# Turning the incidence by transfers and re-ordering small steps in a hypergraph block

## The chip, the cores and the metric

The kernel runs on one core of a Trainium2 chip. The metric is the device time of one execution in microseconds (us), as the median of several runs. The engines are TensorE (PE in the profile, with PEld for its weight loads), VectorE (DVE), ScalarE (ACT), GpSimd (POOL) and SyncE (SP), whose queue here issues every transfer.

## The reference

128 graphs of 128 nodes, 256 input features, 512 hidden ones. In each graph the nonzero pattern of `adj` is the incidence H, and the first row of `adj` holds the weights w.

```python
def hypergraph_conv(x, adj, W, b):
    H = (adj != 0)
    w = adj.reshape(N, -1)[:, :C]
    xw = einsum('ncd,hd->nch', x, W)
    Dn = 1 / einsum('nce,ne->nc', H, w)       # 0 where the sum is 0
    Be = 1 / H.sum(axis=1)
    m = Be[:, :, None] * einsum('nce,nch->neh', H, xw)
    return Dn[:, :, None] * einsum('nce,neh->nch', H, m) + b

h = relu(hypergraph_conv(x, adj, W1, b1))
h = layer_norm(h, gamma, beta)
y = hypergraph_conv(h, adj, W2, b2) + x
out = layernorm(x + y)
```

## The kernel before

The graphs are worked in 32 groups of four. Every engine has its program written out by hand, with one `iteration` per group; iterations 2 to 27 run in a loop of two, the others are written out. Engines meet only at semaphores (`wait(...)` and `.then_inc(...)`), so the order of the calls within an engine's `iteration` is the order in which it works.

Per group the small matrix A = D^-1 H B^-1 H^T (128x128 for each graph) is made first, and both convolutions are products with it. The work on one group is spread over several iterations. Iteration g holds:

- for group g+3: `incidence` on VectorE makes the bf16 pattern `inc_bf` from `adj_sb`; `turn_incidence` on TensorE turns it (four 128x128 products with the identity, into the bank `ps_adj`), and `copy_inc_t` on ScalarE copies it to `inc_t_bf`;
- for group g+2: `sums` on TensorE gives the edge and node sums, `read_sums` and `inverses` on VectorE make `inv` (B^-1 in its first half) and `d_inv`; SP sends `d_inv` to memory and back, spread over all partitions (`spread_d_inv`). GpSimd splits the inverse into bf16 parts (`split_inverses`) and weighs the turned incidence with the high part (`weigh_high`); ScalarE weighs it with the two rests (`weigh_edges`);
- for group g+1: `square_incidence` on TensorE makes H B^-1 H^T from the three weighted copies, `scale_at` on VectorE gives `at_sb`, and `make_u` multiplies x with it;
- for group g: `hidden` (first weights), then on ScalarE `h_block` (relu), `h_high` and `square`; on VectorE `h_low`; GpSimd adds the squares of the four hidden blocks in `add_pair` twice and `add_squares`; `turn_squares` on TensorE turns the result; `second` multiplies by the second weights into `ps_v`;
- for group g-1: VectorE takes the sum of squares, the mean and the variance (`sum_squares`, `h_means`, `h_variances`), GpSimd the power -1/2 (`h_scale`), VectorE scales the rows (`v_rows`), ScalarE and VectorE split them (`v_high`, `low_v`), TensorE mixes them (`mix`), VectorE adds the residual and takes the moments (`z_rows`, `z_moments`, `z_variances`), GpSimd takes the power -1/2 (`z_scale`), VectorE makes the shift (`z_shifts`);
- for group g-2: ScalarE writes the normalised output (`normalise`), SP stores it.

GpSimd's order in an iteration is: `residual`, `h_scale`, `residual`, `split_inverses`, `weigh_high`, `add_pair` twice, `add_squares`, `z_scale`, `edge_columns`, `low_at`. `weigh_high` is one instruction, the line

```python
nc.gpsimd.tensor_tensor(edge_inc[:, p, 0], inc_t_bf[:, p],
                        inv[:, 0:G4].unsqueeze(2).broadcast_to([P, G4, P]), ALU.mult
                        ).then_inc(edge_high_ready, 1)
```

The large products are made in parts (`_hi`, `_lo`), three products for one.

Of the kernel before, what the change touches and what calls it, by code (L numbers as in the profile page):

```python
# [11 lines left out]
P = 128  # L12
# [4 lines left out]
def hypergraph_block(nc, x, adj, w1, b1, gamma, beta, w2, b2, out):  # L17
# [11 lines left out]
    with ctx:  # L29
# [60 lines left out]
        inc_bf = sb("inc_bf", [P, G4, P], BF16)  # L90
# [32 lines left out]
        last_q = ps_adj[:, 0:G4]  # L123
# [12 lines left out]
        d_all_in = [sem(f"d_all_in{p}") for p in range(2)]  # L136

# [34 lines left out]
        first_inc_ready = sem("first_inc_ready")  # L172
        inc_t_ready = sem("inc_t_ready")
# [80 lines left out]

        def whole(k, off, i):
# [11 lines left out]
        def sums_of_squares(k, off):  # L267
            if isinstance(k, int) and grp(k, off) == GROUPS - 1:
                return last_q
            return q_sum  # L270
# [17 lines left out]
        def _(sp):  # L288
# [16 lines left out]

            def store(k, off):
# [21 lines left out]
            def iteration(k, off, first, last):  # L328
                g = grp(k, off)
                if exists(k, off + 4):  # L330
# [3 lines left out]
                if exists(k, off + 2):  # L334
                    spread_d_inv(k, off + 2)
                    wait(sp, u_done, DB * (g + 1))
# [19 lines left out]
        def _(pool):  # L356
# [54 lines left out]
            def weigh_high(k, off):  # L411
                g, p = grp(k, off), off % 2
                wait(pool, inc_t_ready, g + 1)
# [84 lines left out]
            def iteration(k, off, first, last):  # L498
# [27 lines left out]
        def _(act):  # L526
# [20 lines left out]
            def copy_inc_t(k, off):  # L547
# [4 lines left out]
                if isinstance(k, int) and g == 0:  # L552
                    last.then_inc(first_inc_ready, 1)
                if not in_parts(k, off):
                    last = nc.scalar.activation(whole(k, off, 0), turned_inc(k, off)[:, 0:256].bitcast(BF16), ACT.Copy)
# [20 lines left out]
            def weigh_edges(k, off):  # L576
                g, p = grp(k, off), off % 2
                wait(act, inc_t_ready, g + 1)
# [7 lines left out]
                else:  # L586
                    wait(act, inv_ready, g + 1)
# [33 lines left out]
            def first_iteration(k, off):  # L621
# [24 lines left out]
                copy_inc_t(k, off + 3)  # L646
# [17 lines left out]
            def iteration(k, off, first, last):  # L664
# [19 lines left out]
                if exists(k, off + 3):  # L684
                    copy_inc_t(k, off + 3)
# [9 lines left out]
        def _(dve):  # L695
            def incidence(k, off):
                g, p = grp(k, off), off % 2
                wait(dve, adj_in[p], loads(k, off))
                wait(dve, inc_turned, g)
                wait(dve, sums_done, g)  # L700
                nc.vector.tensor_scalar(inc_bf[:, :, :], adj_sb[:, p], 0.0, None, ALU.not_equal
# [13 lines left out]
            def inverses(k, off):  # L715
                g = grp(k, off)
                wait(dve, sums_read, g + 1)
                nc.vector.tensor_scalar(safe[:, :], sums8, TINY, None, ALU.max).then_inc(sums_safe, 1)
# [585 lines left out]
```

## Time and profile before

| | |
|---|---|
| median of 3 runs | 546.9 us (546.65 to 547.58) |
| the profiled execution | 544.6 us, its span 542.8 us |
| TensorE busy | 529.0 us, 97% of the span |
| VectorE, ScalarE, GpSimd busy | 442.7, 442.2, 443.7 us, 82%, 81% and 82% |
| bytes moved | 51.86 MB, mean 96 GB/s |
| granted TensorE clock | 0.994 of full speed over the span |

The span runs from the first to the last instruction. Busy shares are means over the span; of an engine that waits, the table of waits says for whom, and the timelines say when. In a timeline row the first number is the start and the second the time taken, both in us; x4 says that four like instructions are merged in the row; the bracket gives the idle time ahead of it and what ended it.

### The profile page before, as it was taken

The numbers are of one execution on the slowest core, as the hardware profiler recorded it, in microseconds if no ns is written. First come the engines' busy times: TensorE is split into PE (matmuls) and PEld (weight loads), VectorE is DVE, ScalarE is ACT, GpSimd is POOL, SyncE is SP. The second block draws the span as 40 slices with busy tenths as digits, with TensorE's granted clock in tenths as the row PEclk, the third lists the DMA queues.
The fourth block names the chain that finished last, engine by engine and source line by source line (L and its number), as shares of the span: only waits on it lengthen the run. The fifth ranks groups of instructions, "written<-read, shape, count | busy, mean of one in ns | idle before, by whom it ended". The sixth has DMA issues, their size and how long they took to land. (4 is left out here: it accounts for less than half of the span.)

```text
span 542.8 us, 14054 instructions
## 1 busy us (share of the span) xinstructions
PE 529.0 (97%) x4130; PEld 494.0 (91%) x4130; DVE 442.7 (82%) x1050; ACT 442.2 (81%) x816; POOL 443.7 (82%) x487
## 2 busy tenths in 40 slices
PE   8899999999999999999999999999999999999993
PEld 7699999999999999999999999999999999999982
DVE  4667898878889788889878889888888978878886
ACT  4848998888988888889888899888888988887751
POOL 4568888889888888988888988888988888888553
PEclk9989999999999999999999999999999999999998
DMA  8124343234243234244234444324424413323112
GB/s 251 55 79 100 97 118 79 78 114 116 78 116 100 63 108 116 77 116 113 57 101 116 100 93 116 86 71 114 116 77 116 98 65 109 97 74 85 40 39 79
DMA packets 60777, 51.86 MB, mean 96 GB/s; under 512 B 6484, under 2 KB 56408, under 8 KB 60760
## 3 DMA queue, kind: packets, MB, share of 16 engines
q1 hardware_dynamic: 60760, 51.65, 34.8%
q8 instruction: 8, 0.13, 0.1%
q14 instruction: 9, 0.07, 0.0%
HBM read 34.80 MB, written 16.84 MB: 95 GB/s over the span
## 5 line engine op out<-in xcount | busy, mean ns | idle before, releaser
L1122 PE MATMUL ps_v<-w_hi,h_hi 128*128 128x258 f32 x512 | 135.5, 286 | 0.0
L1122 PE MATMUL ps_v<-w_lo,h_hi 128*128 128x256 f32 x512 | 133.1, 283 | 0.0
L532 ACT ACTIVATE h_sb<-hid,b_col 128x512 f32<-128x512 f32 x128 | 87.3, 683 | 48.8 <-PE hid L1082 48.7
L423 POOL TENSOR_TENSOR sq_pair<-h_sq 128x512 f32<-128x512 f32 x63 | 98.6, 1584 | 32.2 <-ACT h_sq L545 32.2
L1122 PE MATMUL ps_v<-w_hi,h_lo 128*128 128x258 f32 x512 | 105.6, 288 | 0.0
L1082 PE MATMUL hid<-u_hi,w_hi 128*128 128x512 f32 x256 | 102.9, 402 | 0.0
L1082 PE MATMUL hid<-u_hi,w_lo 128*128 128x512 f32 x256 | 99.8, 390 | 0.0
L1122 PEld LDWEIGHTS ps_v<-w_hi,h_hi 128*128 128x128 f32 x512 | 98.2, 192 | 0.1
L1122 PEld LDWEIGHTS ps_v<-w_lo,h_hi 128*128 128x128 f32 x512 | 97.0, 189 | 0.0
L599 ACT ACTIVATE out_sb<-z_sb,z_shift,z_rstd 128x256 f32<-128x256 f32 x120 | 62.5, 590 | 36.9 <-DVE z_shift L817 36.9
L751 DVE TENSOR_TENSOR h_lo<-h_sb,h_hi 128x1024 fp32r<-128x1024 f32 x64 | 86.2, 1346 | 4.2 <-ACT h_hi L540 4.1
L374 POOL TENSOR_TENSOR xb_sb<-x_sb,b_half 128x512 f32<-128x512 f32 x64 | 82.8, 1295 | 0.0
L1122 PEld LDWEIGHTS ps_v<-w_hi,h_lo 128*128 128x128 f32 x512 | 79.6, 191 | 0.1
L1082 PE MATMUL hid<-u_lo,w_hi 128*128 128x512 f32 x256 | 78.9, 389 | 0.0
L584 ACT ACTIVATE edge_inc<-inc_t_bf,inv_rest 128x128 bf16<-128x128 bf16 x232 | 70.9, 399 | 0.0
L540 ACT ACTIVATE h_hi<-h_sb 128x1024 fp32r<-128x1024 f32 x64 | 67.4, 1053 | 1.0
L545 ACT ACTIVATE h_sq<-h_sb 128x1024 f32<-128x1024 f32 x64 | 63.8, 1045 | 0.0
L1056 PE MATMUL hid<-at_sb,x_sb 128*128 128x128 f32 x496 | 60.5, 275 | 0.0
L1056 PEld LDWEIGHTS hid<-at_sb,x_sb 128*128 128x128 f32 x496 | 58.1, 192 | 0.0
L1082 PEld LDWEIGHTS hid<-u_lo,w_hi 128*128 128x128 f32 x256 | 48.1, 188 | 10.3 <-DVE u_lo L744 0.2
L787 DVE SCALAR_TENSOR_TENSOR v_sb<-ps_v,h_rstd,t_all 128x256 f32<-128x256 f32 x128 | 55.5, 476 | 1.5 <-issue 0.3
L1082 PEld LDWEIGHTS hid<-u_hi,w_hi 128*128 128x128 f32 x256 | 48.0, 188 | 9.4 <-ACT h_sb L532 0.4
(142 smaller groups left out, 1123.5 us busy)
## 6 DMA issues: line engine op xcount, KB each, us to landing
x_sb<-in_x SPq DMA_DIRECT2D x32, 512.0 KB, 6.1
out<-out_sb SPq DMA_DIRECT2D x30, 512.0 KB, 2.9
adj_sb<-in_adj SPq DMA_DIRECT2D x32, 256.0 KB, 6.1
d_inv_all<-d_inv_rows SPq DMA_DIRECT2D x30, 256.0 KB, 5.2
w_rows<-in_L_gnn_W SPq DMA_DIRECT2D x2, 512.0 KB, 5.5
out<-out_sb SPq DMA_DIRECT2D x3, 256.0 KB, 2.1
d_inv_rows<-d_inv SPq DMA_DIRECT2D x30, 2.0 KB, 1.4
gamma_all<-in_L_gnn_gamma SPq DMA_DIRECT2D x1, 256.0 KB, 6.8
```

The lines of the kernel that those rows point to most:

```text
L374: nc.gpsimd.tensor_tensor(xb_sb[:, p, 2 * q:2 * q + 2], x_sb[:, p, 2 * q:2 * q + 2], b2_half[:, :, :], ALU.add).then_inc(xb_ready, 1)
L423: nc.gpsimd.tensor_tensor(sq_pair[:, i], h_sq[:, 2 * i], h_sq[:, 2 * i + 1], ALU.add).then_inc(pair_ready, 1)
L532: nc.scalar.activation(h_sb[:, hb], ps_hid[hb % 2][:, :], ACT.Relu, bias=b1_col[:, hb:hb + 1]).then_inc(h_ready, 1)
L540: nc.scalar.activation(h_hi[:, two], h_sb[:, two], ACT.Copy).then_inc(h_hi_ready, 1)
L545: nc.scalar.activation(h_sq[:, two], h_sb[:, two], ACT.Square).then_inc(sq_ready, 1)
L584: last = nc.scalar.activation(edge_inc[:, p, part, j], inc_t_bf[:, p, j], ACT.Copy, scale=inv_rest[:, part - 1, j:j + 1])
L599: nc.scalar.activation(out_sb[:, p, b], z_sb[:, b], ACT.Identity, scale=z_rstd[:, p, b:b + 1], bias=z_shift[:, p, b:b + 1]).then_inc(out_r ...
L751: nc.vector.tensor_tensor(h_lo[:, two], h_sb[:, two], h_hi[:, two].bitcast(F32), ALU.subtract).then_inc(h_lo_ready, 1)
L787: nc.vector.scalar_tensor_tensor(v_sb[:, b], ps_v[:, b, 0:d_in], h_rstd[:, b:b + 1], t_all[:, :], ALU.mult, ALU.add).then_inc(v_ready, 1)
L1056: last = nc.tensor.matmul(u_bank(k, off, db)[:, j * P:(j + 1) * P], x_sb[:, p, j, db * P:(db + 1) * P], at_sb[:, p, j], start=True, stop=True)
L1082: last = nc.tensor.matmul(acc[:, :], w[:, db, cols], u[:, db], start=(i == 0), stop=(i == len(terms) - 1))
L1122: last = nc.tensor.matmul(ps_v[:, b, 0:n], h[:, hb, nodes_b], w[:, hb, 0:n], start=(piece == 0 and i == 0), stop=(piece == 2 and i == 1))
```

## The change

`inc_bf` gets two buffers, one for even and one for odd groups. From group 3 on, the incidence is no longer turned on TensorE and copied by ScalarE: SP issues four transposing transfers of 128x128 bf16 (32 KB) from `inc_bf` to `inc_t_bf`, one per graph, behind `spread_d_inv` and ahead of the next load of x. Groups 0 to 2 are still turned on TensorE. On VectorE the inverses of group g+2 are made between the steps of the variance of group g-1, and d_inv, which now also waits for the incidence of group g+3 and for the square of the incidence, stands behind `incidence`. On GpSimd `weigh_high` moves from ahead of the two `add_pair` to behind `add_squares`. On ScalarE `h_block` 2 and 3 move ahead of `h_high` 0 and `v_high` 1. The last group's squares are turned by four products and summed on VectorE, as those of the other groups are, where before TensorE multiplied them with a column of ones; in the last iteration `z_variances` of the previous group moves behind `v_rows`. The first iteration's order is adapted.

```diff
-        inc_bf = sb("inc_bf", [P, G4, P], BF16)
+        inc_bf = sb("inc_bf", [P, 2, G4, P], BF16)
...
+        def wait_inc_t(eng, k, off):
+            if by_dma(k, off):
+
+                wait(eng, inc_t_in[off % 2], 16 * G4 * (k + off // 2 - (1 - off % 2)))
+            else:
+                wait(eng, inc_t_ready, grp(k, off) + 1)
...
+            def turn_incidence(k, off):
+
+                p = off % 2
+                for j in range(G4):
+                    sp.dma_start(inc_t_bf[:, p, j], inc_bf[:, p, j], transpose=True).then_inc(inc_t_in[p], 16)
...
                 if exists(k, off + 2):
                     spread_d_inv(k, off + 2)
+                    if exists(k, off + 3) and not first:
+                        turn_incidence(k, off + 3)
                     wait(sp, u_done, DB * (g + 1))
...
                     split_inverses(k, off + 2)
-                    weigh_high(k, off + 2)
                 add_pair(k, off, 0)
                 add_pair(k, off, 1)
                 add_squares(k, off)
+                if exists(k, off + 2):
+                    weigh_high(k, off + 2)
                 z_scale(k, off - 1, (0, 1))
...
                 v_high(k, off - 1, 0)
+                h_block(k, off, 2)
                 h_high(k, off, 0)
-                h_block(k, off, 2)
+                h_block(k, off, 3)
                 v_high(k, off - 1, 1)
-                h_block(k, off, 3)
                 h_high(k, off, 1)
                 square(k, off, 0)
                 square(k, off, 1)
                 u_high(k, off + 1, 0)
-                if exists(k, off + 3):
-                    copy_inc_t(k, off + 3)
...
                 sum_squares(k, off - 1)
-                h_means(k, off - 1, (0, 1))
-                h_variances(k, off - 1, (0, 1))
+                h_mean_of(k, off - 1, both)
+                if inverted:
+                    read_sums(k, off + 2)
+                h_mean_square(k, off - 1, both)
+                if inverted:
+                    safe_sums(k, off + 2)
+                h_raw_of(k, off - 1, both)
+                if inverted:
+                    invert(k, off + 2)
+                h_var_of(k, off - 1, both)
                 if exists(k, off + 3):
                     incidence(k, off + 3)
+                if inverted:
+                    invert_degrees(k, off + 2)
                 scale_at(k, off + 1)
                 v_rows(k, off - 1, 0)
-                if exists(k, off + 2):
-                    read_sums(k, off + 2)
                 v_rows(k, off - 1, 1)
-                if exists(k, off + 2):
-                    inverses(k, off + 2)
...
                 make_u(k, off + 1, 1)
-                if exists(k, off + 3):
-                    turn_incidence(k, off + 3)
                 second(k, off, 0, (0,))
```

GpSimd's order in the loop's second iteration before the change, from the last step of `split_inverses` to the second of `z_scale` (`edge_inc` is `weigh_high`, `sq_pair` an `add_pair`, `sq_all` `add_squares`):

```order
L408 TENSOR_TENSOR inv_rest<-inv_rest,inv_bf 128x4 [waits inv_split]
L415 TENSOR_TENSOR edge_inc<-inc_t_bf,inv 128x512 [waits s_done,inc_t_ready]
L222 ISA
L423 TENSOR_TENSOR sq_pair<-h_sq 128x512 [waits sq_all_ready,sq_ready]
L222 REGISTER_ALU
L423 TENSOR_TENSOR sq_pair<-h_sq 128x512 [waits sq_all_ready,sq_ready]
L432 TENSOR_TENSOR sq_all<-sq_pair 128x512 [waits sq_turned,pair_ready]
L222 REGISTER_ALU
L445 TENSOR_TENSOR z_var<-z_mv,eps 128x4 [waits out_ready,z_mv_ready]
L448 TENSOR_TENSOR z_rstd<-z_var,minus_half 128x4 [waits z_eps]
```

The same place in the changed kernel:

```order
L434 TENSOR_TENSOR inv_rest<-inv_rest,inv_bf 128x4 [waits inv_split]
L223 ISA
L449 TENSOR_TENSOR sq_pair<-h_sq 128x512 [waits sq_all_ready,sq_ready]
L223 REGISTER_ALU
L449 TENSOR_TENSOR sq_pair<-h_sq 128x512 [waits sq_all_ready,sq_ready]
L458 TENSOR_TENSOR sq_all<-sq_pair 128x512 [waits sq_turned,pair_ready]
L223 ISA
L441 TENSOR_TENSOR edge_inc<-inc_t_bf,inv 128x512 [waits s_done,inc_t_in1]
L223 REGISTER_ALU
L471 TENSOR_TENSOR z_var<-z_mv,eps 128x4 [waits out_ready,z_mv_ready]
L474 TENSOR_TENSOR z_rstd<-z_var,minus_half 128x4 [waits z_eps]
```

`edge_inc` has moved from between the split and the pairs to between the sum of the pairs and `z_var`; it now waits for the transfers' semaphore.

VectorE's order in the loop's second iteration of the changed kernel, from `z_shifts` to the variance (`ps_v<-ps_y` is `read_sums`, `ps_v<-ps_v` the sum of squares). Before, the rows of `ps_v<-ps_y`, `safe` and `inv` stood behind `at_sb`, between and behind the rows of `v_sb`:

```order
L870 SCALAR_TENSOR_TENSOR z_shift<-z_mv,z_rstd 128x4 [waits z_rstd_ready]
L801 TENSOR_REDUCE ps_v<-ps_v 128x4 [waits sq_turned]
L223 REGISTER_ALU
L807 TENSOR_SCALAR h_mean<-ps_v 128x4 [waits sq_turned,v_done]
L741 TENSOR_REDUCE ps_v<-ps_y 128x8 [waits d_inv_ready,sums_done]
L813 TENSOR_TENSOR mean_sq<-ps_v,h_mean 128x4 [waits h_mean_ready]
L747 TENSOR_SCALAR safe<-ps_v 128x8 [waits sums_read]
L820 SCALAR_TENSOR_TENSOR ps_v<-ps_v,mean_sq 128x4 [waits q_summed,mean_sq_ready]
L754 RECIPROCAL inv<-safe 128x8 [waits edge_high_ready,edge_inc_ready,sums_safe]
L826 TENSOR_SCALAR h_var<-ps_v 128x4 [waits h_raw_ready]
```

Three of the inverses' four steps have moved in between the variance's steps; the fourth, `d_inv`, follows the incidence.

## Rows read from the trace of the kernel before

**Rows 1.** The page's section 1: busy time, share and instructions of each engine.
```profile
PE 529.0 (97%) x4130; PEld 494.0 (91%) x4130; DVE 442.7 (82%) x1050; ACT 442.2 (81%) x816; POOL 443.7 (82%) x487
```

**Rows 2.** Timeline of TensorE, iteration 13, make_u to the second product of second.
```profile
234.68 1.95 PE L1056 MATMUL hid<-at_sb,x_sb 128*128 128x128 f32 x16
236.46 0.39 PE L1000 MATMUL ps_adj<-ident_bf,inc_bf 128*128 128x128 bf16 x4
...
236.86 0.28 PE L1122 MATMUL ps_v<-w_lo,h_hi 128*128 128x256 f32 x1
```

**Rows 3.** Timeline of TensorE, iteration 29, the same place, without turning.
```profile
492.29 1.95 PE L1056 MATMUL hid<-at_sb,x_sb 128*128 128x128 f32 x16
...
494.20 0.28 PE L1122 MATMUL ps_v<-w_lo,h_hi 128*128 128x256 f32 x1
```

**Rows 4.** Waits: who waited for whom, us in total, times, longest.
```profile
DVE z_shift L817 <- POOL z_rstd L448: 50.8, 30, 1.7
...
POOL sq_pair L423 <- ACT h_sq L545: 32.2, 32, 5.1
...
DVE ps_v L757 <- PE ps_v L1091: 10.1, 29, 0.7
```

**Rows 5.** Timeline of GpSimd, iteration 13.
```profile
226.31 1.02 POOL L448 TENSOR_TENSOR z_rstd<-z_var,minus_half 128x4 f32<-128x4 f32 x1
...
229.92 1.21 POOL L438 TENSOR_TENSOR h_rstd<-h_var,minus_half 128x4 f32<-128x4 f32 x1
...
233.30 0.20 POOL L406 TENSOR_TENSOR inv_bf<-inv,ones_sq 128x4 bf16<-128x4 f32 x1 [0.90 <-DVE inv L722]
...
235.46 1.04 POOL L415 TENSOR_TENSOR edge_inc<-inc_t_bf,inv 128x512 bf16<-128x512 bf16 x1
237.44 3.16 POOL L423 TENSOR_TENSOR sq_pair<-h_sq 128x512 f32<-128x512 f32 x2 [0.94 <-ACT h_sq L545]
240.68 1.29 POOL L432 TENSOR_TENSOR sq_all<-sq_pair 128x512 f32<-128x512 f32 x1
...
242.27 1.02 POOL L448 TENSOR_TENSOR z_rstd<-z_var,minus_half 128x4 f32<-128x4 f32 x1
```

**Rows 6.** Timeline of ScalarE, iteration 13.
```profile
232.07 0.63 ACT L568 ACTIVATE v_hi<-v_sb 128x512 fp32r<-128x512 f32 x1
...
235.35 1.06 ACT L540 ACTIVATE h_hi<-h_sb 128x1024 fp32r<-128x1024 f32 x1
236.32 1.99 ACT L545 ACTIVATE h_sq<-h_sb 128x1024 f32<-128x1024 f32 x2
```

**Rows 7.** Timeline of VectorE, iteration 13.
```profile
227.75 0.70 DVE L757 TENSOR_REDUCE ps_v<-ps_v 128x4 f32<-128x512 f32 x1 [0.23 <-PE ps_v L1091]
...
229.14 0.16 DVE L779 TENSOR_SCALAR h_var<-ps_v 128x4 f32<-128x4 f32 x1
229.42 0.83 DVE L701 TENSOR_SCALAR inc_bf<-adj_sb 128x512 bf16<-128x512 f32 x1
...
231.16 0.87 DVE L787 SCALAR_TENSOR_TENSOR v_sb<-ps_v,h_rstd,t_all 128x256 f32<-128x256 f32 x2
...
236.97 1.21 DVE L751 TENSOR_TENSOR h_lo<-h_sb,h_hi 128x1024 fp32r<-128x1024 f32 x1
```

**Rows 8.** Timeline of GpSimd, z_rstd on either side of iteration 29.
```profile
483.66 1.02 POOL L448 TENSOR_TENSOR z_rstd<-z_var,minus_half 128x4 f32<-128x4 f32 x1
...
499.57 1.02 POOL L448 TENSOR_TENSOR z_rstd<-z_var,minus_half 128x4 f32<-128x4 f32 x1
```

**Rows 9.** One line's instructions (edge_inc on GpSimd): ns min/median/max, first, last start.
```profile
L415 POOL TENSOR_TENSOR edge_inc<-inc_t_bf,inv x29: 1040/1042/1542, 42.1 to 492.8; 128x512 bf16<-128x512 bf16 x29
```

**Rows 10.** DMA issues: count, KB each, median us from issue to landing.
```profile
d_inv_all<-d_inv_rows SPq DMA_DIRECT2D x30, 256.0 KB, 5.2
...
d_inv_rows<-d_inv SPq DMA_DIRECT2D x30, 2.0 KB, 1.4
```

**Rows 11.** Timeline of SP's queue, iteration 13.
```profile
234.90 0.33 SPq L303 DMA_DIRECT2D d_inv_all<-d_inv_rows  x1
```

**Rows 12.** Groups by line, TensorE: busy us, mean ns of one.
```profile
L1099 PE MATMUL ps_adj<-ones_sq,sq_all 128*128 128x1 f32 x8 | 1.1, 253 | 0.0
```

More of the change, by code:

```diff
@@ L329, in iteration @@
                 g = grp(k, off)
-                if exists(k, off + 4):
+                if first:
+                    load_adj(k, off + 4)
+                    load_adj(k, off + 5)
+                    turn_incidence(k, off + 3)
+                elif exists(k, off + 4) and not (isinstance(k, int) and g == 1):
                     load_adj(k, off + 4)
@@ L586, in weigh_edges @@
                 else:
+                    act.wait_ge(inc_t_ready, g + 1)
                     wait(act, inv_ready, g + 1)
@@ L885, in first_iteration @@
                 scale_at(k, off + 1)
+                incidence(k, off + 3)
                 h_low(k, off, 0)
@@ L892, in first_iteration @@
                 h_low(k, off, 1)
-                incidence(k, off + 3)
                 read_sums(k, off + 2)
@@ L993, in turn_incidence @@
                 wait(pe, inc_ready, g + 1)
-                if isinstance(k, int) and g in (2, 3):
+                if g == 2:
                     pe.wait_ge(at_ready, 2)
-                    wait(pe, inc_t_ready, g)
-                else:
-                    wait(pe, at_ready, g - 1)
                 for j in range(G4):
-                    last = nc.tensor.transpose(turned_inc(k, off)[:, j * 64:(j + 1) * 64].bitcast(BF16), inc_bf[:, j],
+                    last = nc.tensor.transpose(turned_inc(k, off)[:, j * 64:(j + 1) * 64].bitcast(BF16), inc_bf[:, off % 2, j],
                                                ident_bf[:, :])
@@ L1007, in sums @@
                     pe.wait_ge(first_inc_ready, 1)
+                elif isinstance(k, int) and g == 2:
+                    pe.wait_ge(third_inc_ready, 1)
                 else:
-                    wait(pe, inc_t_ready, g + 1)
+                    wait_inc_t(pe, k, off)
                 if isinstance(k, int) and g == 3:
@@ L1037, in square_incidence @@
                     pe.wait_ge(u_lo_ready, 2)
-                elif exists(k, off + 1) and not (isinstance(k, int) and g == 0):
-                    wait(pe, inc_t_ready, g + 2)
+                elif isinstance(k, int) and g == 2:
+                    pe.wait_ge(inc_t_ready, 3)
                 for j in range(G4):
@@ L1088, in turn_squares @@
                 wait(pe, sq_all_ready, g + 1)
-                turned = ps_v[:, :, 512 - P:512]
+                if not exists(k, off + 1):
+                    wait(pe, at_ready, g + 1)
+                turned = turned_squares(k, off)
                 for j in range(G4):
                     last = nc.tensor.transpose(turned[:, j], sq_all[:, j * P:(j + 1) * P], ident[:, :])
-                last.then_inc(sq_turned, 1)
-            def sum_last_squares():
-                pe.wait_ge(sq_all_ready, GROUPS)
-                pe.wait_ge(at_ready, GROUPS)
-                for j in range(G4):
-                    last = nc.tensor.matmul(last_q[:, j:j + 1], sq_all[:, j * P:(j + 1) * P], ones_sq[:, 0:1],
-                                            start=True, stop=True)
                 last.then_inc(sq_turned, 1)
```

95 lines of the change are left out of this document (59 added, 36 removed).

## The prediction

> **What bounds the kernel now.** I read the page's busy shares first: TensorE is busy 97% of the span [rows 1], so the easy reading is that matmul time is all there is. The timeline of TensorE in mid-kernel agrees: products of one iteration follow each other without a gap. The iteration's period comes from two rows 16 iterations apart (make_u of group 13 and of group 29 begin at 234.68 and 492.29 us): 257.61 / 16 = 16.10 us [rows 2, 3].
>
> The table of waits then shows that the other engines wait on each other in a pattern, not on TensorE alone: VectorE waits 50.8 us for GpSimd's z_rstd (30 times, 1.7 each), GpSimd 32.2 us for ScalarE's squares, and after z_shift VectorE waits only 10.1 us, 29 times, for TensorE's turned squares, about 0.35 us each [rows 4]. That last number is what a second ring has to spare. I followed it through the timelines of GpSimd, ScalarE and VectorE over one iteration:
>
> - z_rstd ends at 227.33; GpSimd goes on with group_w, at_lo and xb_sb and ends h_rstd at 231.13, 3.80 later [rows 5]. VectorE's own way to the same point (z_shift, sum of squares at 227.75, the variance, incidence, scaling) is done just as v_sb begins at 231.16 [rows 7].
> - v_hi starts on ScalarE at 232.07, 0.91 after v_sb. From there ScalarE runs back to back to the squares at 236.32, of which the first is over about half way through their 1.99 [rows 6].
> - GpSimd, which had waited 0.94 for that, adds the pairs from 237.44, the sum of the pairs from 240.68, and ends z_rstd at 243.29 [rows 5].
>
> From z_rstd to z_rstd that is 243.29 - 227.33 = 15.96 us. In iteration 29, where TensorE has no incidence to turn, it is 500.59 - 484.68 = 15.91 [rows 8]. So this ring takes 15.9 to 16.1 us by itself, against TensorE's 16.10. Both are bounds. Anything added on the ring lengthens the period almost one for one; anything taken from TensorE alone gives next to nothing.
>
> **The change part by part.**
>
> *Incidence turned by transfers.* Four bf16 products leave TensorE in each of 29 passes. From the start of make_u to the second product of `second` it is 236.86 - 234.68 = 2.18 with them and 494.20 - 492.29 = 1.91 without [rows 2, 3]. 0.27 a pass, 29 x 0.27 = 7.8 us at most: TensorE's own period falls to 15.83. Since the ring stands at 16.0, I count 0.1 of each 0.27 as reachable at best, and nothing once the ring is longer. ScalarE's copy of the turned incidence stood behind the squares, off the ring, and its removal is worth nothing here.
>
> The four transposing transfers are issued by SP behind d_inv_all and ahead of the next load of x. The trace has no such transfer. The first can be issued at about 235.2 (d_inv_all at 234.90 plus 0.33 of issue) [rows 11]; the products that read its result are the sums at the head of the next iteration, 16.7 us after this one's by the sum below, so there is room of some 11 to 12 us. The nearest rows are d_inv_rows, 2 KB in 1.4 us, and d_inv_all, 256 KB in 5.2 us, issue to landing [rows 10]. Four in a row at 1.4 take 5.6 us, at 5.2 they take 20.8. Each of them moves 32 KB, nearer to the small one, so I take them as hidden. Without that cover they cost what they exceed the room by, in 28 or 29 iterations.
>
> The Trainium skill (VectorE: DVE Perf Modes, section The three transpose paths) lists 390 ns for a 128x128 bf16 transpose on TensorE and 1309 ns for the crossbar transfer, and its rules advise TensorE where a PSUM destination will do. By that page four transfers are an estimated 5.2 us, which would fit in the room; by its advice the move is a loss only if that room is missing.
>
> *Inverses between the variance's steps.* Read, guard, reciprocal and the degrees' product now stand ahead of v_sb on VectorE, where before they stood between and behind the v_sb rows. The same four instructions are issued, so nothing is removed, but they are moved onto VectorE's stretch between z_shift and v_sb. The variance's small steps wait for each other (h_var starts 1.39 after the sum of squares although the steps are short), so three of the four fall into those gaps; the fourth, with a wait on the incidence just written, costs 0.1 to 0.3. That stretch runs beside GpSimd's 3.80, so I add 0.05 to the ring (bounds 0 and 0.3) [rows 5, 7]. On the good side GpSimd's split of the inverses, which waited 0.90 [rows 5], comes earlier. It then only waits longer for the squares.
>
> *B^-1's high part behind the squares.* This is the term that decides. Before, `edge_inc` on GpSimd (1.04 at 235.46) was over by 236.50, while GpSimd had still to wait 0.94 for the squares [rows 5]: it cost nothing on the ring. Now it stands between the sum of the pairs and z_scale. z_rstd comes later by its whole length, then z_shift, the sum of squares, h_rstd, v_sb, v_hi and the next squares. Its rows: 29 times, 1.04 at least, median 1.04, 1.54 at most [rows 9]. In the new place VectorE runs operations with a PSUM input or stands still, so I take 1.04 and keep 1.54 for the range.
>
> *What the ring gets back.* The two pairs take 3.16, while one addition of the same shape (sq_all) takes 1.29: 0.58 too long. The first pair starts at 237.44 beside VectorE's h_lo, which runs from 236.97 to 238.18, 0.56 after its input h_hi was ready at 236.41 [rows 5, 6, 7]. With edge_inc gone from GpSimd just there, VectorE's stretch ahead of h_lo runs freer, and h_lo is over earlier relative to the squares. I take 0.35 of the 0.58 (bounds 0 and 0.58).
>
> GpSimd shares its way to SBUF with VectorE when VectorE reads two SBUF inputs, says the Trainium skill (GPSIMD Engine Reference, section Specifications). The trace agrees with it: the two pairs at 3.16 beside h_lo are what it would give; by the page alone one could hope for the full 0.58, by the row h_lo still overlaps the first pair.
>
> *Start and end.* The last group's squares are turned by four products and summed on VectorE in place of eight one-column products (1.1 us busy) [rows 12]. I take 0.3 off the end, bounds 0 and 0.6. Waits of the first iteration: none added that the rows price, 0.
>
> **The sum.** New ring: 16.0 + 1.04 - 0.35 + 0.05 = 16.74 us, TensorE at 15.83 now has about 0.9 of idle in it. Against 16.10 that is +0.64, in 29 iterations +18.6 us, less 0.3: +18.3. On the profiled execution's own 544.6 that gives 562.9; the median of the runs is 546.9, 2.3 above it, so I predict 565 us, 3.3% slower.
>
> Likeliest case's range. Short end: ring 15.9 + 1.04 - 0.58 = 16.36, +0.26 x 29 = +7.5, less 0.6: 554. Long end: 16.1 + 1.04 + 0.3 = 17.44, +1.34 x 29 = +39; the middle of the bounds on the contended terms (edge_inc 1.04 to 1.54 in half of the iterations) ends at about +32: 579. So the likeliest case has 554 to 579 for itself.
>
> **The rivals.**
>
> *Only TensorE binds; the change does what it takes away (faster).* Then all 7.8 us come back: 546.9 - 7.8 = 539. For it speak 97% and the gapless products [rows 1, 2]. It needs the ring to be at or under 15.83 with 1.04 more in it, so 1.2 us of it must vanish; the pairs hold 0.58 at most. The point that decides is whether the ring has 1.2 us to spare; the only spare time seen in it is the 0.35 us that VectorE waits for the turned squares after z_shift [rows 4], which speaks against. Chance 0.12.
>
> *Gains and losses cancel.* The ring shortens as far as the bounds allow and half of edge_inc's time is hidden under z_mv's own lateness: period 16.0 to 16.2, 544 to 550. Against it: z_mv is ready before the pairs' sum ends, else z_rstd would not follow it at once (242.27 after 240.68 + 1.29) [rows 5]. Chance 0.06, half of it within 0.2% or faster.
>
> *The transfers come late (slower still).* At 3.5 us each, one after the other, four take 14, some 2.3 over the room: 28 x 2.3 = +64 on top, 629. At 5.2 it would be far more. For it: they queue behind d_inv_all on the same queue, 5.2 us to land [rows 10]. Chance 0.06.
>
> *Likeliest, the ring lengthened by edge_inc, as summed.* Chance 0.76.
>
> **How the numbers follow.** The range 548 to 587 holds the likeliest case with its long edge and most of the cancelling one; it leaves out the faster rival (0.12), the late transfers but for small ones, and a little of each edge, together 0.2. 0.2% (1.1 us) is about what a measurement of this kernel can tell from no change: faster 0.14, same 0.03, slower 0.83.
>
> **What would show it.** In the profile after: TensorE's busy share falls to about 94%, with idle at the head of each iteration; iteration period near 16.7; GpSimd's wait for the squares grows from about 1.1 to 3 us or more per iteration; VectorE's wait for z_rstd grows from 1.7 by about 1, and its wait for the turned squares disappears; the transposes land within 11 us of the first issue. Wrong if the period is under 16.1 (the ring was not a ring), if edge_inc there takes under 0.5 us, or if the sums wait for the transfers.

## The result and the profile after

The changed kernel takes 569.75 us (median of 4 runs, 569.66 to 570.75) against 546.77 us (4 runs, 544.42 to 547.58): ratio 1.0448, 95% interval 1.0415 to 1.048. It is slower by 4.5%; 565 was predicted, with 548 to 587 as the range.

Section 1 of the page, as [rows 1]:

```profile
PE 540.7 (95%) x4010; PEld 488.2 (86%) x4010; DVE 428.9 (75%) x1051; ACT 424.4 (75%) x787; POOL 403.8 (71%) x487
```

There are 120 products fewer on TensorE (x4130 to x4010), and it is no longer busy all the time: 95% for 97%. Every engine idles more. The period comes from two z_shifts 27 iterations apart in VectorE's timeline:

```profile
47.99 0.17 DVE L870 SCALAR_TENSOR_TENSOR z_shift<-z_mv,z_rstd 128x4 f32<-128x4 f32 x1 [2.73 <-POOL z_rstd L474]
...
509.75 0.16 DVE L870 SCALAR_TENSOR_TENSOR z_shift<-z_mv,z_rstd 128x4 f32<-128x4 f32 x1 [2.72 <-POOL z_rstd L474]
```

(509.75 - 47.99) / 27 = 17.10 us, against 16.10. The first of them is 2.0 us earlier than before (49.99). 27 periods of 1.00 less those 2.0 are 25.0 us, by which the second of them is late (484.71 before); the two profiled executions, 570.75 and 544.63, differ by 26.1. So nearly all of the loss is in the period, and a little of it is given back by the start.

The table of waits, as [rows 4] (us in total, times, longest):

```profile
POOL sq_pair L449 <- ACT h_sq L572: 128.5, 32, 5.3
DVE z_shift L870 <- POOL z_rstd L474: 79.6, 30, 2.7
ACT out_sb L628 <- DVE z_shift L870: 75.4, 31, 5.6
...
DVE h_lo L795 <- ACT h_hi L567: 26.9, 32, 1.2
ACT v_hi L596 <- DVE v_sb L840: 25.5, 30, 1.0
...
PE ps_y L1085 <- POOL group_w L406: 11.7, 28, 0.4
```

GpSimd waits four times as long for the squares (32.2 before), VectorE's wait for z_rstd has grown from 1.7 to 2.7 an iteration, and its wait for the turned squares is gone. Two waits have come up: VectorE's h_lo for h_hi, nearly 0.9 us in each iteration (4.1 us in all before), and a small one of the sums for group_w.

GpSimd's timeline over one iteration, as [rows 5] (start, us, and in brackets the idle time ahead and what ended it):

```profile
235.14 1.02 POOL L474 TENSOR_TENSOR z_rstd<-z_var,minus_half 128x4 f32<-128x4 f32 x1
...
238.75 1.20 POOL L464 TENSOR_TENSOR h_rstd<-h_var,minus_half 128x4 f32<-128x4 f32 x1
...
246.50 3.04 POOL L449 TENSOR_TENSOR sq_pair<-h_sq 128x512 f32<-128x512 f32 x2 [3.81 <-ACT h_sq L572]
249.62 1.29 POOL L458 TENSOR_TENSOR sq_all<-sq_pair 128x512 f32<-128x512 f32 x1
250.87 1.04 POOL L441 TENSOR_TENSOR edge_inc<-inc_t_bf,inv 128x512 bf16<-128x512 bf16 x1
251.87 0.20 POOL L471 TENSOR_TENSOR z_var<-z_mv,eps 128x4 f32<-128x4 f32 x1
252.21 1.02 POOL L474 TENSOR_TENSOR z_rstd<-z_var,minus_half 128x4 f32<-128x4 f32 x1
```

z_rstd ends at 236.16 and at 253.23: a ring of 17.07 us, with edge_inc in it. VectorE's timeline of the same iteration, as [rows 7]:

```profile
237.99 1.08 DVE L730 TENSOR_SCALAR inc_bf<-adj_sb 128x512 bf16<-128x512 f32 x1 [0.17 <-issue]
239.10 0.16 DVE L763 SCALAR_TENSOR_TENSOR d_inv<-ps_v,inv 128x4 f32<-128x4 f32 x1
239.37 1.08 DVE L783 TENSOR_TENSOR at_sb<-ps_adj,d_inv_all 128x512 f32<-128x512 f32 x1
240.35 1.67 DVE L840 SCALAR_TENSOR_TENSOR v_sb<-ps_v,h_rstd,t_all 128x256 f32<-128x256 f32 x4
...
243.56 1.23 DVE L795 TENSOR_TENSOR h_lo<-h_sb,h_hi 128x1024 fp32r<-128x1024 f32 x1 [0.93 <-ACT h_hi L567]
244.70 0.68 DVE L849 SCALAR_TENSOR_TENSOR z_sb<-xb_sb,ps_y 128x512 f32<-128x512 f32 x1
245.30 0.69 DVE L967 TENSOR_TENSOR v_lo<-v_sb,v_hi 128x512 fp32r<-128x512 f32 x1
245.90 1.22 DVE L795 TENSOR_TENSOR h_lo<-h_sb,h_hi 128x1024 fp32r<-128x1024 f32 x1
```

v_sb starts 4.19 us after z_rstd's end (3.83 before), and directly behind at_sb: h_rstd was over at 239.95, so it is now VectorE and not GpSimd that sets it. The second h_lo and the pairs lie upon each other as before; what that means came out only in the experiments.

edge_inc on GpSimd, as [rows 9]: 1.04 us each time, and the 1.54 at most of before is gone.

```profile
L441 POOL TENSOR_TENSOR edge_inc<-inc_t_bf,inv x29: 1031/1042/1054, 45.6 to 523.8; 128x512 bf16<-128x512 bf16 x29
```

SP's queue, as [rows 11], and the DMA issues, as [rows 10] (KB each, median us from issue to landing):

```profile
241.87 0.33 SPq L316 DMA_DIRECT2D d_inv_all<-d_inv_rows  x1
242.25 4.93 SPq L323 DMA_TRANSPOSE inc_t_bf<-inc_bf  x4
```
```profile
d_inv_all<-d_inv_rows SPq DMA_DIRECT2D x30, 256.0 KB, 3.9
inc_t_bf<-inc_bf SPq DMA_TRANSPOSE x116, 2.4
...
d_inv_rows<-d_inv SPq DMA_DIRECT2D x30, 2.0 KB, 2.9
```

Each transpose holds SP for 1.23 us on average (4.93 / 4). These four have landed 2.3 to 3.8 us after their issue (4.6 at most in the whole run), so the last, issued at 245.95, is in at 249.7 at the latest. TensorE's timeline has the sums at 253.53, after a wait of 0.42 for group_w and none for a transfer:

```profile
253.53 0.24 PE L1085 MATMUL ps_y<-count_w,inc_bf 128*128 128x3 bf16 x4 [0.42 <-POOL group_w L406]
```

### The profile page after: what moved, and what is told of

It is laid out like the page before. It is cut to its first block and busy times, and to the rows that moved or that the text cites. A ratio compares the mean times of both kernels' runs of the same rounds, so it can differ in the third digit from the quotient of the medians.

```text
span 569.0 us, 13939 instructions
## 1 busy us (share of the span) xinstructions
PE 540.7 (95%) x4010; PEld 488.2 (86%) x4010; DVE 428.9 (75%) x1051; ACT 424.4 (75%) x787; POOL 403.8 (71%) x487
## 3 DMA queue, kind: packets, MB, share of 16 engines
HBM read 34.80 MB, written 16.84 MB: 91 GB/s over the span
## 5 line engine op out<-in xcount | busy, mean ns | idle before, releaser
L449 POOL TENSOR_TENSOR sq_pair<-h_sq 128x512 f32<-128x512 f32 x63 | 94.7, 1523 | 128.5 <-ACT h_sq L572 128.5
L1174 PE MATMUL ps_v<-w_hi,h_lo 128*128 128x258 f32 x512 | 107.3, 291 | 0.2 <-DVE h_lo L795 0.2
L795 DVE TENSOR_TENSOR h_lo<-h_sb,h_hi 128x1024 fp32r<-128x1024 f32 x64 | 79.1, 1235 | 26.9 <-ACT h_hi L567 26.9
L870 DVE SCALAR_TENSOR_TENSOR z_shift<-z_mv,z_rstd 128x4 f32<-128x4 f32 (+1 forms) x32 | 6.3, 197 | 79.6 <-POOL z_rstd L474 79.6
L596 ACT ACTIVATE v_hi<-v_sb 128x512 fp32r<-128x512 f32 x62 | 39.1, 631 | 25.5 <-DVE v_sb L840 25.5
```

What stands on the lines that cost most here:

```text
L449: nc.gpsimd.tensor_tensor(sq_pair[:, i], h_sq[:, 2 * i], h_sq[:, 2 * i + 1], ALU.add).then_inc(pair_ready, 1)
L596: nc.scalar.activation(v_hi[:, rows], v_sb[:, rows], ACT.Copy).then_inc(v_hi_ready, 1)
L795: nc.vector.tensor_tensor(h_lo[:, two], h_sb[:, two], h_hi[:, two].bitcast(F32), ALU.subtract).then_inc(h_lo_ready, 1)
L1174: last = nc.tensor.matmul(ps_v[:, b, 0:n], h[:, hb, nodes_b], w[:, hb, 0:n], start=(piece == 0 and i == 0), stop=(piece == 2 and i == 1))
```

## The experiments

Each ratio is to the kernel before, run on the same chip beside it; its median there was 544.3 to 544.9 us. Periods are from z_shifts 22 to 27 iterations apart.

### One part of the change undone at a time

**r1: the high product back ahead of the pairs.**

```diff
                     split_inverses(k, off + 2)
+                    weigh_high(k, off + 2)
                 add_pair(k, off, 0)
                 add_pair(k, off, 1)
                 add_squares(k, off)
-                if exists(k, off + 2):
-                    weigh_high(k, off + 2)
```

> The changed kernel with the weighing by B^-1's high part back ahead of the pairs; all else stays changed. Ring theory: the instruction (1.04 us in the profile after) leaves the ring from z_rstd to z_rstd, the period falls from 17.10 to about 16.05, and 29 x 1.05 = 30 us come back: about 540 to 545 us. Rival, the transfers or the longer row of steps on VectorE cost the time: the period stays near 17 and the time within 5 us of 570.

Measured: 541.65 us (541.26 to 542.19), ratio 0.9937 (0.9907 to 0.9967), period 16.09. That one row's place is worth 28 us: 1.01 in each of 28 iterations. Without it the rest of the change beats both kernels, by 0.6% the one before. That 0.6% is not in the loop, whose period is that of the kernel before: the first z_shift comes 2.6 us earlier (47.38 for 49.99). Of VectorE and GpSimd one iteration, for the comparisons below:

```profile
247.89 1.23 DVE L794 TENSOR_TENSOR h_lo<-h_sb,h_hi 128x1024 fp32r<-128x1024 f32 x1 [0.82 <-ACT h_hi L566]
...
250.23 1.22 DVE L794 TENSOR_TENSOR h_lo<-h_sb,h_hi 128x1024 fp32r<-128x1024 f32 x1
```
```profile
246.44 1.52 POOL L441 TENSOR_TENSOR edge_inc<-inc_t_bf,inv 128x512 bf16<-128x512 bf16 x1
250.83 3.02 POOL L449 TENSOR_TENSOR sq_pair<-h_sq 128x512 f32<-128x512 f32 x2 [2.87 <-ACT h_sq L571]
```

**r4: half of it ahead of the pairs, half behind.**

```diff
                     split_inverses(k, off + 2)
+                    weigh_high(k, off + 2, (0,))
...
                 if exists(k, off + 2):
-                    weigh_high(k, off + 2)
+                    weigh_high(k, off + 2, (1,))
```

> The changed kernel with the weighing by the high part cut in two: two graphs ahead of the pairs, two behind the squares. Ring theory: half of 1.04 us stays on the ring, period about 16.6, time half way between r1 and the changed kernel: about 556 us. Rival, a threshold (what waits is a resource or a semaphore and not the length): the time of one of the two ends, 570 or 543.

Measured: 558.06 us, ratio 1.0236 (1.0174 to 1.0298), period 16.68. A half takes 0.60, and leaving one behind the pairs costs 16.68 - 16.09 = 0.59: the row's whole length goes into the period, at both sizes.

**r3: the inverses at their old places.**

```diff
                 sum_squares(k, off - 1)
-                h_mean_of(k, off - 1, both)
-                if inverted:
-                    read_sums(k, off + 2)
...
+                h_moments(k, off - 1, both)
...
                 v_rows(k, off - 1, 0)
+                if inverted:
+                    read_sums(k, off + 2)
                 v_rows(k, off - 1, 1)
+                if inverted:
+                    inverses(k, off + 2)
```

> The changed kernel with the four steps of the inverses back between and behind the v_sb rows. Ring theory with VectorE at its head: from the end of z_rstd to v_sb it is 4.19 us in the profile after and 3.83 to 3.96 before, so the period falls by 0.25 to 0.35, 29 x 0.3 = 9 us: about 561 us. Rival, GpSimd's 3.8 us of at_lo, xb_sb and h_rstd set the head and VectorE only runs beside it: no change, 570 us.

Measured: 561.56 us, ratio 1.0307 (1.0244 to 1.0369), period 16.80. The interleaving costs 0.30 us an iteration.

**r10: ScalarE's old order, h_high and v_high ahead of the next block of h.**

```diff
-                h_block(k, off, 2)
                 h_high(k, off, 0)
-                h_block(k, off, 3)
+                h_block(k, off, 2)
                 v_high(k, off - 1, 1)
+                h_block(k, off, 3)
                 h_high(k, off, 1)
```

> The changed kernel with ScalarE's old order: h_high 0 ahead of h_block 2, h_block 3 behind v_high 1. Theory: the new order makes h_hi, and with it VectorE's h_lo, later against the squares, so that h_lo runs beside the first pair on GpSimd (two pairs 3.04 us in the changed kernel, 2.63 in the kernel before with edge_inc moved). Then the pairs fall to about 2.63, the period from 17.10 to about 16.7, and 29 x 0.4 = 12 us come back: about 558 us. Rival: the sum of ScalarE's work ahead of the squares is the same in both orders, so the order is worth nothing: 570 us.

Measured: 563.14 us (562.84 to 563.73), ratio 1.036 (1.0334 to 1.0386), period 16.86: 6.6 us less than the change, 0.24 an iteration, about half of what I expected. The pairs did fall to 2.65, but they start 0.14 later after z_rstd's end than in the changed kernel.

### One part alone, in the kernel before

**r2: only the high product behind the squares.** The reverse of r1's edit, made to the kernel before:

```diff
-                    weigh_high(k, off + 2)
                 add_pair(k, off, 0)
                 add_pair(k, off, 1)
                 add_squares(k, off)
+                if exists(k, off + 2):
+                    weigh_high(k, off + 2)
```

> The kernel before with only the weighing by B^-1's high part moved behind the squares: no transfers, the old order on VectorE and ScalarE. Ring theory: 16.1 + 1.04 less 0.1 to 0.2 for the freer pairs, period about 16.9 to 17.0, 29 x 0.85 = +25 us: about 570 us. Rival, the move is covered and something else slowed the changed kernel: 547 us.

Measured: 557.17 us, ratio 1.023 (1.0158 to 1.0303), period 16.56. Not 570: an edit whose row takes 1.04 costs 0.46 here, and the pairs take 2.63 in place of 3.16. The two timelines of VectorE show a row that is shorter by 0.68. Before (edge_inc ran from 235.46 to 236.50 on GpSimd [rows 5]):

```profile
235.69 1.36 DVE L914 TENSOR_TENSOR v_lo<-v_sb,v_hi 128x512 fp32r<-128x512 f32 x1
236.97 1.21 DVE L751 TENSOR_TENSOR h_lo<-h_sb,h_hi 128x1024 fp32r<-128x1024 f32 x1
```

And r2, VectorE, then GpSimd:

```profile
241.33 0.68 DVE L915 TENSOR_TENSOR v_lo<-v_sb,v_hi 128x512 fp32r<-128x512 f32 x1
242.08 1.23 DVE L752 TENSOR_TENSOR h_lo<-h_sb,h_hi 128x1024 fp32r<-128x1024 f32 x1
```
```profile
243.08 2.63 POOL L423 TENSOR_TENSOR sq_pair<-h_sq 128x512 f32<-128x512 f32 x2 [1.93 <-ACT h_sq L546]
```

In the kernel before, v_lo starts while edge_inc is under way, and ends 0.55 after edge_inc does (237.05 and 236.50); with nothing there it takes 0.68. That is so in every second iteration of the kernel before; in the others it is the second h_lo that starts beside edge_inc and takes 1.8 us for 1.21.

**r5: only the transfers, the two buffers and the new start and end.** The change with the edits of r1, r3 and r10 together.

> Of the change only the transposing transfers, the two buffers and the new start and end: the high part's weighing, the inverses and ScalarE's order are as before. Ring theory: TensorE needs 0.27 us less a pass, but the ring from z_rstd to z_rstd holds the period at 15.9 to 16.1, so at most 0.2 x 29 = 6 us, with the 3 us that the new start saves 536 to 543 us; without those 3 us nothing. Rival, TensorE alone binds: the full 7.8 us and the start's 3 us: 534 us.

Measured: 543.87 us (543.37 to 545.72), ratio 0.9992 (0.9966 to 1.0017), period 16.21. The first sum of squares comes at 31.30 for 34.56, so the start saves 3.3 us; the loop's period is 0.11 longer and takes the same back over 28 iterations. None of TensorE's 7.8 us returned, and the trace says where they went: the first product with v_lo starts 0.35 behind the product before it, just after v_lo is over at 231.99, where in the kernel before it follows after 0.12 (234.08, 234.20). TensorE is there earlier and waits for VectorE, in 26 iterations (the weight load's wait, PEld, was 0.4 us in all before).

```profile
231.69 0.28 PE L1183 MATMUL ps_y<-v_hi,at_lo 128*128 128x256 f32 x1
232.04 0.39 PE L1183 MATMUL ps_y<-v_lo,at_hi 128*128 128x256 f32 x1
```
```profile
231.30 0.69 DVE L966 TENSOR_TENSOR v_lo<-v_sb,v_hi 128x512 fp32r<-128x512 f32 x1
```
```profile
PEld ps_y L1183 <- DVE v_lo L966: 9.1, 26, 0.4
```

### Shortening the ring

Since only the ring counts, I tried to take 0.8 us off its head: h_rstd ahead of the first residual on GpSimd, and the scaling of A behind the v rows on VectorE.

```diff
+                h_scale(k, off - 1, (0, 1))
                 residual(k, off, 0)
-                h_scale(k, off - 1, (0, 1))
                 residual(k, off, 1)
...
-                scale_at(k, off + 1)
                 v_rows(k, off - 1, 0)
                 v_rows(k, off - 1, 1)
+                scale_at(k, off + 1)
```

**r7: these two edits in the kernel before.**

> The kernel before, with the ring shortened and nothing else: on VectorE scale_at behind the v_sb rows, on GpSimd h_scale ahead of the first residual. TensorE still turns the incidence. Theory of two bounds: the ring gets about 1 us spare, TensorE holds the period at 16.10, so no change: 545 us, within 2. Rival, the ring alone is the bound: up to 1 us a pass, 516 us.

Measured: 573.37 us (572.43 to 574.25), ratio 1.0548 (1.0517 to 1.0578), period 17.13. A miss by 28 us, to the other side.

**r6: the same two edits in r1.**

> Transfers and inverses as changed, the high part's weighing back ahead of the pairs, and the ring shortened as in the run beside this one. Theory of two bounds: now TensorE's 0.27 us a pass can come back, period 15.83, 29 x 0.27 = 7.8 us and the start's 3 us: about 534 us. Rival, the transfers give nothing because something else (the longer way of the new order on ScalarE and VectorE to TensorE's operands) holds TensorE: 541 us as with the weighing back alone.

Measured: 564.7 us, ratio 1.0386 (1.035 to 1.0422), period 16.84. The same miss, 23 us above r1. In both, h_lo takes 1.65 us on average for 1.24 in the changed kernel, and TensorE waits for it. I put this down to VectorE: the scaling of A lengthens its work between the v rows and z_mv by 1.08. The next three kernels test that.

**r12: r1 with GpSimd's edit alone** (the upper piece of the diff above).

> As the kernel of 541.65 us, with only GpSimd's half of the shortened ring: h_rstd ahead of the first residual. VectorE's order is as it was, and there the v rows wait for VectorE's own row of work and not for h_rstd: no change, 541.6 us. If what made the two kernels with the shortened ring slower (+23 and +29 us) was GpSimd's order, this one has it too, at 550 us or more; if it was the scaling of A put behind the v rows on VectorE, it stays at 541.6.

Measured: 563.57 us (563.46 to 564.13), ratio 1.0362 (1.0326 to 1.0399), period 16.88. So it was not VectorE's order: with that unchanged, GpSimd's edit alone gives the whole loss of r6. In the kernel before (r7) the two edits were not taken apart. Its timelines in one iteration, GpSimd first:

```profile
239.16 1.04 POOL L441 TENSOR_TENSOR edge_inc<-inc_t_bf,inv 128x512 bf16<-128x512 bf16 x1
242.20 3.65 POOL L449 TENSOR_TENSOR sq_pair<-h_sq 128x512 f32<-128x512 f32 x2 [2.00 <-ACT h_sq L571]
...
247.68 0.20 POOL L471 TENSOR_TENSOR z_var<-z_mv,eps 128x4 f32<-128x4 f32 x1 [0.46 <-DVE z_mv L864]
```
```profile
239.26 2.01 DVE L794 TENSOR_TENSOR h_lo<-h_sb,h_hi 128x1024 fp32r<-128x1024 f32 x1 [0.96 <-ACT h_hi L566]
...
242.40 2.31 DVE L794 TENSOR_TENSOR h_lo<-h_sb,h_hi 128x1024 fp32r<-128x1024 f32 x1
```

The first h_lo starts 0.10 after edge_inc, and ends 1.07 after edge_inc's end: it has waited for nearly the whole of that row. The second starts 0.20 after the first pair and waits for that. TensorE then waits 1.02 us for that h_lo. z_mv starts 14.95 us after z_rstd's end, for 13.45 in r1, and now z_var waits 0.46 for it. In r1, with one residual on either side of h_rstd, edge_inc comes within VectorE's wait for h_hi and ends as h_lo starts (247.96 and 247.89). In r12 both residuals stand behind h_rstd, for which GpSimd first stands idle for 0.66; edge_inc so begins 7.0 us after z_rstd's end, for 6.0 in r1. An edit to rows 5 us earlier decides which of the two is first.

These rows are those of every second iteration. In the one behind it h_lo takes 1.23, but TensorE's lost 1.02 arrives there: VectorE waits 0.83 for the turned squares, and its v rows start 4.67 after z_rstd's end (253.71 and 249.04) for 3.80.

```profile
250.06 0.70 DVE L800 TENSOR_REDUCE ps_v<-ps_v 128x4 f32<-128x512 f32 x1 [0.83 <-PE ps_v L1151]
```

**r11: r1 with the mask and the degrees' inverses behind the v rows on VectorE**, GpSimd as it was.

```diff
-                if exists(k, off + 3):
-                    incidence(k, off + 3)
-                if inverted:
-                    invert_degrees(k, off + 2)
                 scale_at(k, off + 1)
                 v_rows(k, off - 1, 0)
                 v_rows(k, off - 1, 1)
+                if exists(k, off + 3):
+                    incidence(k, off + 3)
+                if inverted:
+                    invert_degrees(k, off + 2)
```

> As the changed kernel with the high product back ahead of the pairs (541.65 us, period 16.09), and on VectorE the adjacency's mask (inc_bf, 0.72 us) and the degree inverses (d_inv, 0.16 us) moved from ahead of the scaling of A to behind the v rows; GpSimd's order as it was. There the v rows start at 244.62, behind VectorE's own row of work, and h_rstd was done at 244.21: they can start 0.41 us earlier, so the ring falls to 15.68 us and TensorE's own 15.83 binds: 541.65 - 0.26 x 28 = about 534 us. In that kernel VectorE waits 0.82 us for h_hi ahead of the first h_lo, which takes up the 0.88 us moved, so the second h_lo doesn't slide over the pairs. The rival: the v rows' tail on VectorE up to z_mv gets 0.88 us longer as it did by 1.08 us in the two kernels with the shortened ring, h_lo and the pairs then lie upon each other and stretch (1.2 to 2.1 us and more), and it is at 550 us or more. If the ring isn't what binds there, it stays at 541.6. The transposes come some 2.9 us later, and land at about 254.4 + 2.9 at worst against the sums of the next iteration at 257.3, so they may be just late: a wait of PE for them would show it.

Measured: 541.03 us (540.53 to 541.69), ratio 0.993 (0.9902 to 0.9958), period 16.06. Neither 534 nor 550: as fast as r1. The v rows do start earlier, 3.77 us after z_rstd's end for 4.19. Of VectorE and GpSimd one iteration:

```profile
243.82 1.66 DVE L839 SCALAR_TENSOR_TENSOR v_sb<-ps_v,h_rstd,t_all 128x256 f32<-128x256 f32 x4 [0.47 <-POOL h_rstd L464]
...
247.10 1.67 DVE L794 TENSOR_TENSOR h_lo<-h_sb,h_hi 128x1024 fp32r<-128x1024 f32 x1 [0.46 <-ACT h_hi L566]
...
249.90 1.21 DVE L794 TENSOR_TENSOR h_lo<-h_sb,h_hi 128x1024 fp32r<-128x1024 f32 x1
```
```profile
246.66 1.04 POOL L441 TENSOR_TENSOR edge_inc<-inc_t_bf,inv 128x512 bf16<-128x512 bf16 x1
250.04 3.47 POOL L449 TENSOR_TENSOR sq_pair<-h_sq 128x512 f32<-128x512 f32 x2 [2.35 <-ACT h_sq L571]
```

0.42 us is gained at the head and given back at the pairs, which take 3.47 for r1's 3.02. They start 0.4 us earlier, but the second h_lo, put off by the first one's wait for edge_inc, is over 11.06 after z_rstd's end, no earlier than r1's 11.02. TensorE waited for none of the transposes.

**r13: r1 with both, r11's edit and r12's.**

> Both of the two edits: mask and degree inverses behind the v rows on VectorE, h_rstd ahead of the first residual on GpSimd. h_rstd is done at about 243.8 and the scaling of A at 243.6, so the v rows start 0.8 us earlier than in the kernel of 541.65 us: ring 15.3 us, so that TensorE's 15.83 binds with room, 534 us, the same as with the first edit alone. The rival, VectorE's tail over the pairs, gives 550 us or more.

Measured: 545.0 us, ratio 1.0011 (0.999 to 1.0033), period 16.11, neither 534 nor 550. GpSimd's edit, worth 22 us in r12, is worth 4 here: h_lo takes 1.29 on average and it is edge_inc that waits (1.69 on average, for 1.26 in r1). The same edit costs according to who comes first.

### The transfers' room

**r8: four further transposes per group, into a spare tile, ahead of the four that are used.**

```diff
+                for j in range(4):
+                    sp.dma_start(spare[:, p, j], inc_bf[:, p, j], transpose=True).then_inc(inc_t_in[p], 16)
                 for j in range(G4):
                     sp.dma_start(inc_t_bf[:, p, j], inc_bf[:, p, j], transpose=True).then_inc(inc_t_in[p], 16)
```

The waits for `inc_t_in` count eight transfers in place of four.

> The changed kernel with four further transposes per group into a spare tile, ahead of the four that are used: it adds work and changes no result. Issue takes 1.23 us each, so the used ones land 4.93 us later, at about 254.5 against the sums at 253.5 of the same stretch: 1 us late, in each iteration if nothing hides it, some 17 us more with what the ring has left to give (587 us). If the transfers were the bound already, it would be 29 x 4.9 = 142 us more; if they have more room than 4.9 us, nothing (570 us).

Measured: 596.9 us (595.29 to 601.33), ratio 1.0999 (1.094 to 1.1058), period 17.88: 27 us more than the change, for the 17 expected. The table of waits has the late transfers:

```profile
PE ps_y L1088 <- DMA inc_t_bf<-inc_bf: 30.8, 21, 3.6
```

Of 29 passes 21 wait, by 1.5 us on average. So the room that the change leaves is under 4.9 us, as its own timeline says (249.7 to 253.5), and the transfers are hidden, but only just by the measure of one more operation of such a kind on SP.

The 27 us (24.5 between the profiled executions) are not the waits alone. The granted clock, which stays at full speed in the changed kernel's loop, falls here to its lower level (1.2 GHz) six times between 91 and 470 us, for 3.4 us each, 0.3 to 1.7 us after TensorE had waited 1.6 to 3.6 us for a transfer. The six iterations with such a fall take 19.2 to 21.2 us; the other 22 take 17.26 on average, 0.16 over the change. A seventh fall comes at 39.8 us, in a stretch of 3.4 us in which TensorE stands idle, and the first z_shift is 4.3 us later than in the change. In these places wait and clock were not separated; the expectation had no term for the clock.

## Why the prediction was right, and where it was not

**The ring.** Right in what it forecast, but not shown by the number that it was read from. The prediction said that the period is that of a ring through z_rstd, h_rstd, v_sb, the squares and the pairs, not TensorE's alone, and that edge_inc behind the pairs' sum goes into it by its whole length. r1 and r4 show it by 1.04 and by a half, and r5 shows the other side: 0.27 us a pass off TensorE gives the loop nothing, as TensorE then waits for v_lo. The rival that only TensorE binds fell with the result and with r5, and that gains and losses cancel fell with the result. But the 15.96 us "by itself" is no length of the ring's own: any row comes back after a period on average. The kernel before alternates, and the next z_rstd ends at 259.57, 16.28 after 243.29.

```profile
258.55 1.02 POOL L448 TENSOR_TENSOR z_rstd<-z_var,minus_half 128x4 f32<-128x4 f32 x1
```

Only the runs prove the second bound.

**edge_inc, +1.04.** Right: 1.01 by r1 (17.10 - 16.09), and 1031 to 1054 ns by its row.

**What the ring gets back, -0.35 by freer pairs.** The amount was taken for a chance overlap. It is a strict order. The pairs take 2.40 to 2.42 us plus what is left of the second h_lo when the first pair starts, here in one iteration of seven kernels:

| kernel | h_lo ends | pairs start | rest of h_lo | pairs take | difference |
|---|---|---|---|---|---|
| before | 238.18 | 237.44 | 0.74 | 3.16 | 2.42 |
| after | 247.12 | 246.50 | 0.62 | 3.04 | 2.42 |
| r1 | 251.45 | 250.83 | 0.62 | 3.02 | 2.40 |
| r2 | 243.31 | 243.08 | 0.23 | 2.63 | 2.40 |
| r5 | 236.14 | 235.21 | 0.93 | 3.34 | 2.41 |
| r10 | 243.76 | 243.52 | 0.24 | 2.65 | 2.41 |
| r11 | 251.11 | 250.04 | 1.07 | 3.47 | 2.40 |

The same holds to 0.03 us in all of the 26 iterations in mid-kernel of these seven and of r3, r4, r8 and r13; in r6, r7 and r12 it fails just where the first pair starts ahead of h_lo, which then waits itself. The two pairs by themselves so take 2.41, and were 0.74 too long before, not 0.58 as the prediction reckoned from sq_all.

So the ring runs not from ScalarE's squares to the pairs but through VectorE's second h_lo: a pair can't run until that is over. Whatever starts second waits for the other's instruction to end, in either direction (r12 shows h_lo waiting, this table the pairs). The Trainium skill (SBUF — State Buffer, section Terms) says that VectorE and GpSimd hold a shared port pair in turn and for a full instruction, and that the loser fully blocks; these rows agree, to 0.03 us.

With this the change can be summed again, by the stretch from z_rstd's end to the end of the second h_lo, behind which 5.1 us follow (6.1 with edge_inc). It alternates between two values in the kernel before, so I take means over 22 iterations: 10.98 before (10.84 and 11.12), 10.44 in r2, 11.00 after, and 10.68 in r3 and 10.75 in r10.

- Clearing edge_inc from VectorE's way: 10.44 - 10.98 = -0.54, in r2. The mechanism was the predicted one, VectorE's stretch ahead of the second h_lo runs freer, through v_lo in every second iteration and through h_lo in the others. The term was -0.35 with 0.58 as its bound, so it was mis-sized.
- **Inverses, +0.05.** Mis-sized: +0.30 in the period by r3, the upper bound. With them VectorE's row to v_sb takes 4.19 and no longer fits beside GpSimd's 3.8. The gaps were real: h_var comes 1.39 after the sum of squares, as before, so three steps of the four cost nothing. The mask doesn't cost anything either: it takes 1.08 for 0.83, but is over 2.91 us after z_rstd's end, as before (2.92). It is the fourth, d_inv, between the mask and at_sb: at_sb starts 3.21 after z_rstd's end for 2.84, and v_sb with it.
- **ScalarE's order**, which the sum put at nothing without a reason: +0.24 by r10. h_hi comes 0.9 us late for h_lo (26.9 us in the table of waits), and through the second h_lo that is on the ring.

```profile
230.17 1.05 DVE L739 TENSOR_TENSOR at_sb<-ps_adj,d_inv_all 128x512 f32<-128x512 f32 x1
```

-0.54 + 0.30 + 0.24 + 1.00 = +1.00, as measured from 16.10 to 17.10; nothing is left for the transfers. The prediction had +0.64 over 16.10: its three side terms came to -0.30 in the sum and to 0.00 on the chip. This is the step that was off.

So that 565 lies only 4.8 us under 569.75 is in part luck. Between the profiled executions +18.3 was forecast and +26.1 came. The 2.3 us added because the median before lay above its profiled execution made up for some of it, and they were scatter: in the later sets the kernel before has medians of 544.3 to 544.9.

**Start and end, 0 and -0.3.** The first sum of squares comes 3.2 us earlier (31.32 for 34.56), 2.0 of which are left at the first z_shift. Without them it would stand near 572, further from the 565. The end gained nothing: from the third last z_shift (516.18 before, 542.22 after) to the end of the span it is 26.63 and 26.75 us.

**The transfers hidden.** Right: room 11.3 us from the first issue (242.25 to 253.53), as said; they need 7.4 of it at most, since SP issues them 1.23 us apart, where 5.2 to 5.6 was estimated. That the move loses only without this room was my own inference; by r5 the transfers alone neither lose nor gain (ratio 0.9992). r8 shows what the rival would have looked like.

**TensorE's own 15.83.** No run reached it as a period. The shortest is 16.06 (r11), and the table of waits hardly shows TensorE waiting there. But waits under 0.15 us don't enter the table, and in r1 the products with v_lo and h_lo and the ones right behind them start up to 0.1 us later behind the one ahead than in the kernel before (one at 251.51, its h_lo being over at 251.45). That makes 0.27 us an iteration, just what the transposes had taken; in r11 it is 0.25. So TensorE's own work is near 15.8, and it waits for VectorE in short pieces. Whether a still shorter ring would bring 15.83 is open.

**Signs named ahead.** GpSimd's wait at 3.8 an iteration, VectorE's at 2.7, and the wait for the turned squares gone all came. TensorE's share was 95% for the 94% named, the period 17.1 for 16.7.

## What to carry to other kernels

Follow the loop-carried ring, the chain that comes back to its own first step one iteration later, with the end of each stage's blocker, not just its input: when VectorE reads two SBUF operands, the GpSimd instruction that starts meanwhile is part of VectorE's chain, and the other way round. A row moved a few places is paid in full behind the stage that others wait for, and free ahead of it, so look for the engine's idle gap ahead of the wait. Where two engines take turns on one resource, moving a row on one of them by a tenth of a microsecond can cost a whole instruction on the other.

## What the hardware showed

- The port's order, above: in r12 h_lo starts 0.10 us behind edge_inc and takes 2.01 us for 1.22, in a kernel that takes 22 us more in the whole. The wait stands in the row's own duration, not as idle time, so the table of waits doesn't show it.
- Small operations suffer as much as large ones. GpSimd's product of 128x4 in the split of the inverses takes 0.20 us by itself, and 1.05 in r2 beside the first h_lo (at 239.81, h_lo from 239.59 to 240.80).
- A transposing transfer of 32 KB holds the issuing queue for 1.1 to 1.24 us, where a plain one in the loop holds it mostly 0.33 to 0.40.
- With four of them per group, d_inv_rows, 2 KB, takes 2.9 us to landing for 1.4 [rows 10], though it is issued before its own group's transposes; why was not tested.
